# First attention of a decoder: scores from one head's own 32 rows, one masked copy of keys for four heads

### Which function is being tuned?

```python
q1, k1, q2, k2, v = (heads(x @ w.T) for w in (q1_w, k1_w, q2_w, k2_w, v_w))   # (B, 16, S, 16)
attn1 = softmax(q1 @ k1.T / sqrt(16))
attn2 = softmax(q2 @ k2.T / sqrt(16))
out = (attn1 - lam * attn2) @ v
x = layernorm(x + out_as_rows @ o_w.T)
# ... five more stages, which the change doesn't touch
```

### Which lines change?

The mask `rowsel` gets two columns in place of eight: column w is 1/4 (the scale) in the rows of pair w of every head, else 0. GpSimd writes one masked copy of the keys, two halves of 256 columns, with one instruction in place of eight, and waits for the output matmuls ahead of it. A score matmul takes the 32 rows of its own head of `QK` and of `Kz`.

```diff
-        rowsel = sb("rowsel", [P, 2 * GRP])
+        rowsel = sb("rowsel", [P, 2])
-        Kz = [a.rearrange("p (j w n) -> p j w n", j=GRP, w=2) for a in (att[:, 4096:6144], rope_t[:, :])]
+        Kz = [att[:, 4096 + 512 * i:4608 + 512 * i] for i in (0, 1)]
...
-                pe.wait_ge(S["a_kz"], 4 * r + j + 1)
+                pe.wait_ge(S["a_kz"], r + 1)
...
-                pe.matmul(bank[u % 4][:, :], QK[par][:, s * P:(s + 1) * P],
-                          Kz[par][:, j, :, :].rearrange("p w n -> p (w n)"), start=True, stop=True).then_inc(S["a_s"], 1)
+                pe.matmul(bank[u % 4][:, :], QK[par][32 * j:32 * j + 32, s * P:(s + 1) * P],
+                          Kz[par][32 * j:32 * j + 32, :], start=True, stop=True).then_inc(S["a_s"], 1)
...
                 pool.wait_ge(S["a_qk"], r + 1)
-                for j in range(GRP):
-                    if j == GRP - 1 and used is not None:
-                        pool.wait_ge(S["a_pv"], used)
-                    elif j == GRP - 1:
-                        pool.wait_ge(S["a_vs"], 4)
-                    for w in range(2):
-                        ins = pool.tensor_tensor(Kz[par][:, j, w, :], QK[par][:, SEQ:512],
-                                                 rowsel[:, 2 * j + w:2 * j + w + 1].broadcast_to([P, SEQ]), ALU.mult)
-                    ins.then_inc(S["a_kz"], 1)
+                if used is not None:
+                    pool.wait_ge(S["a_pv"], used)
+                else:
+                    pool.wait_ge(S["a_vs"], 4)
+                pool.tensor_tensor(Kz[par].rearrange("p (w n) -> p w n", w=2),
+                                   QK[par][:, SEQ:512].unsqueeze(1).broadcast_to([P, 2, SEQ]),
+                                   rowsel[:, :].unsqueeze(2).broadcast_to([P, 2, SEQ]), ALU.mult).then_inc(S["a_kz"], 1)
                 g = r // BATCH
                 pool.tensor_copy(Vg[par][:, :, :], v0[:, ds(2 * b, 2), ds(g * GRP * HD0, GRP * HD0)]).then_inc(S["a_vg"], 1)
```

More of the change, by code:

```diff
@@ L1570, in layout @@
     a["kidx"] = c(np.broadcast_to(np.arange(SEQ, dtype=f), (P, SEQ)))
[L1571 to L1574, removed]
+    a["rowsel"] = c(np.tile(np.repeat(np.eye(2, dtype=f), HD0, 0), (GRP, 1)) * f(HD0 ** -0.5))
     half = ROPE // 2
```

### What did one profiled run look like?

The page is one execution under the profiler, slowest core; times in us unless marked ns, Lnnn a source line. Parts: engine busy times, 40 slices in busy tenths (PEclk is TensorE's granted clock), DMA queues, the critical chain, the costliest instruction groups (busy, mean ns, idle before and its releaser), DMA issues.

```text
span 1039.3 us, 15675 instructions
## 1 busy us (share of the span) xinstructions
PE 968.4 (93%) x4480; PEld 618.4 (60%) x4480; DVE 676.8 (65%) x2301; ACT 493.1 (47%) x1578; POOL 197.7 (19%) x319
## 2 busy tenths in 40 slices
PE   6889888888779999999999999999999999999996
PEld 4444444445534867777777768875555555675553
DVE  3999999998875445454544454225777777636675
ACT  2777877774643034444444443014555656613221
POOL 1443334441120281000000000112222222010000
PEclk9999999998969999999999999999999999999998
DMA  9400000000020000010101000011000000000000
GB/s 322 166 10 0 10 0 10 0 1 1 22 81 1 1 16 31 16 30 15 30 15 30 15 15 1 1 51 51 1 1 0 0 0 0 1 1 1 5 11 26
DMA packets 8917, 25.69 MB, mean 25 GB/s; under 512 B 1872, under 2 KB 4304, under 8 KB 8016
## 3 DMA queue, kind: packets, MB, share of 16 engines
q1 hardware_dynamic: 8880, 25.24, 7.1%
HBM read 24.18 MB, written 1.05 MB: 24 GB/s over the span
## 4 chain that ended last, share of the span: by engine, by line
PE 75%; DVE 16%; issue 6%; ACT 1%; DMA 1%; POOL 1%; DVEq 1%; SPq 0%; POOLq 0%; ACTq 0%
PE bank L838 11%; PE bank L1274 7%; PE bank L1067 6%; PE bank L844 5%; PE bank L884 5%; PE bank L1051 5%; PE bank L457 4%; PE bank L1039 3%; PE bank L1059 3%; DVE nmax L561 3%; PE bank L1074 3%; PE bank L786 3%; PE bank L876 3%; PE bank L862 3%; PE bank L776 2%
## 5 line engine op out<-in xcount | busy, mean ns | idle before, releaser
L838 PE MATMUL bank<-xT,wD 128*128 128x512 f32 x256 | 120.1, 593 | 1.1 <-ACT att L927 1.1
L286 POOL TENSOR_SCALAR vareps<-mv 128x1 f32<-128x1 f32 x48 | 13.3, 277 | 549.8 <-DVE mv L268 461.7
L987 DVE COPY big<-bank 128x256 f32 (+1 forms) x64 | 27.2, 425 | 103.6 <-PE bank L877 103.4
L934 ACT ACTIVATE E<-E,nmax 128x128 f32<-128x128 f32 (+1 forms) x128 | 57.1, 447 | 77.5 <-DVE nmax L970 77.5
L561 DVE TENSOR_REDUCE nmax<-bank 128x2 f32<-128x512 f32 x128 | 87.4, 683 | 5.9 <-PE bank L457 5.8
L516 ACT ACTIVATE csg<-bank,nmax 128x256 f32<-128x256 f32 x128 | 59.5, 469 | 36.8 <-DVE nmax L561 36.8
L1274 PE MATMUL bank<-big,xT 128*128 128x512 f32 x160 | 72.6, 596 | 0.0
L295 ACT COPY xT<-bank 128x256 f32<-128x256 f32 x32 | 11.9, 372 | 123.6 <-PE bank L241 123.6
L1140 ACT COPY PT<-bank 128x512 f32<-128x512 f32 x64 | 37.5, 585 | 68.9 <-PE bank L1059 68.9
L1067 PE MATMUL bank<-PT,kvtok 128*64 128x256 f32 x256 | 68.9, 392 | 0.7 <-ACT PT L1140 0.7
L457 PE MATMUL bank<-rope_t,PT 128*128 128x512 f32 x128 | 67.8, 611 | 1.2 <-issue 1.2
(11 more groups left out here) (221 smaller groups left out, 2224.2 us busy)
## 6 DMA issues: line engine op xcount, KB each, us to landing
wD<-in_wD SPq DMA_DIRECT2D x16, 384.0 KB, 3.0
big<-in_wF SPq DMA_DIRECT2D x1, 2560.0 KB, 8.8
big<-in_woE SPq DMA_DIRECT2D x1, 2048.0 KB, 18.0
woD<-in_woD SPq DMA_DIRECT2D x1, 2048.0 KB, 7.4
xT<-in_xT SPq DMA_DIRECT2D x1, 1024.0 KB, 4.9
wqk<-in_wqk SPq DMA_DIRECT2D x4, 256.0 KB, 2.6
woD<-in_ctxtok SPq DMA_DIRECT2D x2, 512.0 KB, 7.4
big<-in_ctxT SPq DMA_DIRECT2D x1, 1024.0 KB, 7.9
```

Source lines behind the costliest of these rows:

```text
L838: ins = pe.matmul(bk[:, :], wD[par][:, c % 2, k, :], xT[:, k, (c // 2) * 512:(c // 2) * 512 + 512], start=(k == 0), stop=(k == KD - 1))
L934: ins = act.activation(E2[b % 2][:, c], E2[b % 2][:, c], ACT.Exp, scale=-1.0, bias=nmax[:, b, s:s + 1], accum_out=sums[:, b, s:s + 1])
```

### How long did it take before?

| | |
|---|---|
| time, median of 3 runs | 1042.98 us (1042.36 to 1044.07) |
| span of the profiled execution | 1039.3 us |
| PE busy | 968.4 us (93%) |
| DVE busy | 676.8 us (65%) |
| ACT busy | 493.1 us (47%) |
| POOL busy | 197.7 us (19%) |
| L605, masked keys on POOL, x128 | 41.0 + 38.8 us |
| L457, scores on PE, x256 (2 records a unit) | 67.8 + 65.1 us |

### What did the forecast say?

VectorE bounds the first attention at 13.9 us a round; after, TensorE's 11.3 us plus a 1.4 us wait gives 12.7, nearly level with VectorE, taken as 12.9. Fifteen rounds gain 15 us: 1028 us, range 1016 to 1040.

### Did it help?

The edit cost 19.1% of the run time.

The changed kernel takes 1242.11 us (1236.41 to 1243.8 in 4 runs) against 1043.02 us before: a ratio of 1.1914, 95% interval 1.1878 to 1.195. It is 199 us slower.

What follows compares the result with a forecast made beforehand.

Steps and rivals of the forecast that it cites:

- Scores stream as many columns as before, so I expect no gain from 32 rows on TensorE.: First attention, TensorE: 32-row scores gain nothing; a score with its transposes stays at 1.08 us, eight a round.
- VectorE sets the pace and GpSimd's copies hold it up.: First attention before: VectorE has no idle time, a round takes 13.9 us; its operations stretch while GpSimd's eight copies run.
- One copy of about 1.2 us in place of 4.88.: GpSimd, each round: 512 columns of masked copy instead of 2048, about 1.2 us for 4.88 if time goes by columns.
- A new wait of about 1.4 us a round on TensorE.: Copy starts only after the output matmuls; the next round's first score needs it, so TensorE stands still about 1.4 us.
- A round of 12.7 us by TensorE's work, a time of 1028 us.: First attention: 11.3 us of TensorE work plus the wait; 12.9 us with interference, fifteen rounds gaining about 1 us each.
- The named way to a slower kernel, a copy of 3 us: Two broadcast operands make the copy 3 us, TensorE waits throughout: round 14.5 us, about 1052 us; slower by over 0.2%: 0.08.
- TensorE's work in a round was put at 11.3 us: First attention: eight scores with transposes at 1.08 us, two projections of about 0.85 us, about 1 us of output matmuls.

### Why was the prediction wrong?

The main cause: with score matmuls on 32 rows the granted clock of TensorE stood at 0.50 (1.2 GHz) through the first attention, where it had been 1.00 (2.4 GHz). Taking the scores back to 128 rows, with all else of the change kept, brought the clock to 1.00 and the time from 1242.11 to 1025.72 us; putting 32 rows alone into the kernel before brought 0.50 and 1235.07 us, against 1041.41 us for the kernel before, measured alongside.

Point by point:

- **"Scores stream as many columns as before, so I expect no gain from 32 rows on TensorE."** This is the step that failed. That 32 rows would bring no gain was right, but the sum also had them cost nothing: every term of TensorE's work stood at the full clock, and a change of rows between matmuls was put at nothing, without a reason from the trace. A score with its transposes took 2.62 us, not 1.08, and a round 27.16 us, not 12.9. TensorE became the bound; VectorE idled 229.8 us waiting for scores.
- **VectorE sets the pace and GpSimd's copies hold it up.** Right for the kernel before: with one copy a round and 128-row scores, VectorE's stretched operations shrank to those under one copy (one took 0.83 us, and 0.34 outside it).
- **One copy of about 1.2 us in place of 4.88.** It took 1.04 us.
- **A new wait of about 1.4 us a round on TensorE.** It is there: TensorE stood idle for the copy for 0.73 us a round in the changed kernel, and for 0.98 us with 128-row scores. With those it neither held the clock down nor undid the gain.
- **A round of 12.7 us by TensorE's work, a time of 1028 us.** With 128-row scores the round was 12.74 us and the time 1025.72 us. So the terms about copy, wait and contention held, but only where the scores drive 128 rows, and that kernel leaves out the zeroing of the other heads; the outcome of the change itself was decided by the term that was left out.
- **The named way to a slower kernel, a copy of 3 us** for which TensorE waits, didn't come (1.04 us); the way that came was not on the list.

The loss has two parts. TensorE's work in a round was put at 11.3 us at full clock; at half that is 22.6 us, and with the 0.73 us for which TensorE stands idle for the copy it is a round of 23.3 us. The round of 27.16 us leaves about 3.8 us: the changes between 32-row scores and 128-row transposes and projections. This fits what a unit, a score with its two transposes, shows: at half clock it took 2.62 us with 32-row scores and 2.13 us with 128-row scores (a short stretch of the kernel before at 0.50), and eight times the 0.49 us between them are 3.9 us. At full clock, with an added 128-row matmul of 256 columns in each unit of both kernels, it took 1.90 us with 32-row and 1.52 us with 128-row scores. So of some 14.4 us a round between the changed kernel and the same with 128-row scores, about 11 are the clock and the rest the changes, less a little for a shorter wait; this split is worked out, not measured by a run of its own.

The Trainium skill, "TensorEngine Tiling (Array Packing)", section "Key Properties", says that changing the tiling mode, not just the tile, drains TensorE. The traces agree in kind: a change of rows costs 0.38 us a unit at full clock, 0.49 us at half. That a drain makes up this cost is not shown.

Could the rows be a mere companion of something else? Four findings say no. The wait: with scores on 128 rows it is there at clock 1.00, and with scores on 32 rows and the old eight copies, where it is gone, the clock is 0.50. The busy time: in that last kernel TensorE was busy 100% of the windows. The columns: one more matmul of 256 columns a unit left the clock at 0.50 when it drove 32 rows (1363.52 us) and lifted it to 0.67 to 0.88 in windows of 40 us when it drove 128 (1185.96 us). The data: in the kernel before 96 of the 128 rows of each score met nothing but zeros in the keys, and the clock was 1.00; leaving these rows out, with the same eight copies, brought 0.50.

The Trainium skill, "TensorE: Matmul & The Clock Gate", Part 1, section "What's actually happening", says that the activity monitor sets the clock by how busy TensorE has been recently. Here an engine busy 100% of the time, as the profile counts it, was held at 0.50 with 32-row scores; being busy in the profile's sense was not enough, and the measurement decides.

How the first fall came is visible, too: TensorE was idle for 5.0 us ahead of its first score in the changed kernel, and the clock read 0.81 at 22 to 24 us and 0.50 from 24 us on. With the scores of that kernel put back on 128 rows the clock fell after the same wait (4.1 us of idle time, 0.50 at 24 to 26 us), but was 1.00 from 28 us on. The kernel before fell after a wait as well (0.50 at 36 to 38 us), and was back at 1.00 by 40 us. So waits have a part: in the first attention the falls seen came with a wait or soon after one, and with 32-row scores the clock didn't come back. With the added 128-row matmul and 32-row scores it did come back, and each of ten falls between 60 and 380 us came soon after a wait for the copy; with that matmul and 128-row scores the same kind of wait brought none.

What stays open: whether 32-row scores would also pull down a full clock with no wait before, since every kernel with them lost it around the wait ahead of its first score; where between 32 and 128 rows the clock holds (64 rows gave both levels in one run, and 1206.18 us); and whether a kernel that keeps one masked copy, drives 128 rows and zeroes the other heads in another way, for instance in the queries, keeps the 1.6% gain. That wasn't tried; the kernel with 128-row scores that took 1025.72 us leaves the zeroing out, so four heads' products add up in its scores.

### What carries over to other kernels?

Cutting a matmul's contraction from 128 rows to 32 saves no column, and where such matmuls fill a stage it can halve the clock of everything on TensorE there: 132.9 us of scores became 260.6 us, and output matmuls that nobody touched went from 1.06 to 1.91 us. Zero padding to 128 rows is not waste in that sense; look first at making the zeros cheaper, where up to about 16 us lay here (1041.41 us with eight masked copies a round, 1025.72 us with one and full rows, though without the zeroing of other heads). Before trusting a sum of durations for a change to a matmul's shape, ask whether the granted clock of the rows it was read from will still hold, and read that clock first in the trace after.

### What did the runs show of the hardware that was not expected?

- The granted clock with scores of 512 columns on 32, 64 and 128 rows, transposes of 128 rows in between: 0.50 throughout; 0.50 to 0.66 in windows of 40 us between 60 and 300 us; 1.00.
- Added work can be a gain: a matmul on 128 rows that nothing reads, 256 columns in each of 128 units, made the 32-row kernel 56 us faster (1242.11 to 1185.96 us); the same matmul on 32 rows made it 121 us slower (1363.52 us).
- Changing between 32-row and 128-row matmuls cost 0.49 us a unit at half clock and 0.38 us at full, in start-to-start times; with 64-row scores it was 0.49 us at half and 0.34 us at full (a unit of 1.42 us against 1.08).
- On GpSimd one product of 512 columns took 1.04 us where eight of 256 columns took 4.88; that is 2.0 ns a column against 2.4, so the two broadcast operands of the one copy cost nothing that shows.
